# Orders of the engine programs set anew, with three slots for the expert product, four for gated tokens, and joined score products

### Which function is being tuned?

```
h = tok(x, table)                              # (32, 512, 64)
h = h + attn(layernorm(h))                     # q, k, v, gates; scan with running maximum; rms norm
h = h + ffn(layernorm(h))

# ffn(x):
h = rmsnorm(x, ln1_w); q, k = rope(h @ wq.T), rope(h @ wk.T); v = h @ wv.T
att = softmax(where(causal, q @ k.T / 4, -1e30))
x = x + (att @ v) @ wo.T
flat = rmsnorm(x, ln2_w)
weights = normalised top 2 of softmax(flat @ router_w.T)
for e in range(8):
    out = out + weights[:, e:e+1] * ((silu(flat @ w1[e].T) * (flat @ w3[e].T)) @ w2[e].T)
return x + out
```

### Which lines change?

The product hh has three slots instead of two, so VectorE's hh of chunk k waits for the down product of chunk k-3 and no longer of k-2. `xg` has four slots instead of six, so the gated tokens of experts 4 and 5 wait for the h3 products of the first three chunks, those of 6 and 7 for the first six. In the exponent pass, where two or four heads share a bank (query columns from 256 and from 384 on), one product covers two heads, which share their keys. All four lists are set anew. Step names that an engine does nothing for are skipped by it.

```diff
--- before.py
+++ after.py
@@ -17,7 +17,7 @@
 NE, HID = 8, 170
 REST = HID - P
 NCH = NE + NE // 2
-RING = 6
+RING = 4
 NEG = -1.0e30
 LOADS = 24
 CASTS = 6
@@ -145,7 +145,7 @@
         ynT = hnT
         yn = x2[:, :, :].rearrange("p (t b) (h d) -> p t b h d", b=2, h=NH)
         hsq = atm[:, 0, :].rearrange("p (g d) -> p g d", d=D)
-        hh = sb("hh", [P, 2, 2, T])
+        hh = sb("hh", [P, 3, 2, T])
         ot = sb("ot", [P, G, D])
 
 
@@ -171,20 +171,20 @@
 
 
 
-        ORDER = ("x0 b38 x1 a32 m0 b39 b5 m1 a33 x2 f0 b40 c0 a34 m2 m3 c1 m4 c2 m5 d1 m6 x3 d2 m18 b41 g1 x4 x5 "
-            "g2 m19 d3 c3 g3 g4 a35 g7 c4 x6 c5 b6 b7 m7 b8 b9 m8 d4 b10 m11 b11 m9 d5 a36 b12 m10 c6 b13 a37 "
-            "b42 g8 c7 x7 d6 b14 m12 b15 a38 m13 b16 g9 b17 d7 b18 g5 g18 b19 c8 b20 d8 d9 b21 c9 g17 e0 m14 "
-            "g6 m15 b43 b22 c10 g10 d10 g19 c11 e1 e2 g11 d11 c22 b23 g12 e7 c23 q0 e8 e11 b24 m16 b25 m17 "
-            "b26 g13 b27 g14 g15 q1 q2 q3 g16 e12 b28 q4 e3 b29 b30 h0 b31 e4").split()
-
-        READ_ACT = ("b38 m0 m1 b39 b5 c0 b40 b41 g1 a34 c1 c2 c3 g4 c4 g7 a36 c5 m7 m8 m11 m10 c6 m12 g8 c7 g9 g5 c8 "
-            "g18 c9 m15 b22 e0 c10 g17 g10 g19 e1 e7 c22 b23 b24 q0 b25 g12 b26 b27 g14 b28 b29 e3 b30 b31 h0").split()
-
-        READ_DVE = ("x0 x1 a32 a33 x2 g1 c0 m2 g2 c1 m3 m4 m5 c2 x3 x4 x5 m6 m18 c3 m19 a35 c4 x6 a37 b6 b8 b9 b10 "
-            "b11 c5 m9 b12 m12 c6 m13 b13 x7 b14 b16 b17 m14 b18 c7 b19 c8 b20 b21 m15 b43 c9 m16 c10 c11 g6 "
-            "e2 m17 e8 g11 e11 c23 e12 g13 g15 e4 g16 q1 q2 q3").split()
-
-        READ_POOL = ("b38 b39 b40 b41 g2 g3 m5 f0 b42 a37 m13 m14 a38 m16 m17 g15 g16 q2 q4").split()
+        ORDER = ("x0 x1 b38 a32 m0 g1 a33 b39 m1 b5 c0 m2 m3 c1 b40 m4 g2 c2 x2 x3 m5 d1 d2 m6 x4 g3 m18 x5 m19 d3 "
+            "c3 g4 a34 c4 a35 g7 m7 c5 b41 m8 b6 b7 b8 x6 d4 b9 m11 b10 g8 b11 c6 b12 m9 d5 b13 m10 m12 b42 "
+            "c7 b14 g9 b15 b16 b17 d6 x7 b18 c8 b19 g5 b20 d7 d8 b21 a36 c9 e0 b43 g18 m13 e1 m14 g17 g6 b22 "
+            "f0 c10 d9 e2 g10 m15 c11 d10 e7 d11 c22 b23 e8 g19 c23 a37 q0 g11 g12 b24 a38 b25 b26 m16 g13 "
+            "e11 g14 g15 e12 b27 q1 q2 g16 q3 b28 e3 b29 b30 e4 h0 b31 q4 m17").split()
+
+        READ_ACT = ("b38 m0 m1 b39 b5 b40 c0 g1 c1 b41 c2 c3 g4 a34 c4 g7 m7 m8 m11 c5 g8 a36 c6 m10 m12 g9 c7 g5 g18 "
+            "c8 c9 g17 e0 b22 m15 c10 g10 e1 e7 g19 c22 b23 b24 g12 q0 b25 b26 g14 b27 b28 e3 b29 b30 h0 b31").split()
+
+        READ_DVE = ("g1 x0 x1 a32 a33 c0 m2 g2 c1 m3 m4 m5 x2 c2 x3 x4 x5 c3 m6 m18 m19 c4 a35 c5 b6 x6 b8 b9 b10 b11 "
+            "a37 b12 m9 c6 m12 b13 m13 b14 b16 b17 c7 b18 x7 m14 b19 c8 b20 b21 b43 m15 c9 g6 m16 c10 e2 c11 "
+            "e8 m17 g11 g13 e11 c23 q1 g15 e12 g16 e4 q2 q3").split()
+
+        READ_POOL = ("b38 b39 b40 b41 g2 g3 m5 f0 b42 a37 a38 m13 m14 m16 g15 g16 q2 m17 q4").split()
 
 
         MAXIMA = [(f"b{6 + 8 * b + 2 * t + x}", b, t, h, m) for b in range(2) for t in range(NT) for x in range(2)
@@ -446,7 +446,7 @@
 
                 pe.wait_ge(s["hh"], upto("hh", n, j + 1))
                 for b in range(2):
-                    last = mm(obank[D * b:D * b + D, :], w2[:, j, :], hh[:, j % 2, b, :],
+                    last = mm(obank[D * b:D * b + D, :], w2[:, j, :], hh[:, j % 3, b, :],
                               start=j == 0, stop=j == NCH - 1)
                 last.then_inc(s["pe_down"], 1)
 
@@ -591,9 +591,10 @@
                             if u >= 3:
                                 pe.wait_ge(s["pexp"], upto("pexp", n, u - 2))
                             w = T - t * P
-                            for x in range(m):
-                                mm(ering[u % 3][:, x * w:(x + 1) * w], ks[:, b * NKV + (h + x) // 2, t * P:(t + 1) * P],
-                                   qs[:, b * NH + h + x, t * P:T], start=x == 0, stop=False,
+                            both = min(m, 2)
+                            for x in range(0, m, both):
+                                mm(ering[u % 3][:, x * w:(x + both) * w], ks[:, b * NKV + (h + x) // 2, t * P:(t + 1) * P],
+                                   qs[:, b * NH + h + x:b * NH + h + x + both, t * P:T], start=x == 0, stop=False,
                                    skip_group_check=True)
                             ends = ering[u % 3][:, 0:m * w].rearrange("p (h w) -> p h w", w=w)[:, :, 0:P]
                             last = mm(ends, identb[:, :], maskb[:, P:2 * P].unsqueeze(1).to_broadcast([P, m, P]),
@@ -1166,9 +1167,9 @@
 
                         dve.wait_ge(s["silu"], upto("silu", n, k + 1))
                         dve.wait_ge(s["pe_h3"], upto("pe_h3", n, k + 1))
-                        if k >= 2:
-                            dve.wait_ge(s["pe_down"], upto("pe_down", n, k - 1))
-                        tt(out=hh[:, k % 2, :, :], in0=h3pair, in1=sl[:, k % 2, :, :],
+                        if k >= 3:
+                            dve.wait_ge(s["pe_down"], upto("pe_down", n, k - 2))
+                        tt(out=hh[:, k % 3, :, :], in0=h3pair, in1=sl[:, k % 2, :, :],
                            op=ALU.mult).then_inc(s["hh"], 1)
                     if step == "c23":
                         dve.wait_ge(s["pe_moe"], upto("pe_moe", n, NTH[step]))
```

### What does the profiler show before the change?

How to read it: one execution, slowest core, us unless ns; L and a number is a source line. 1 busy time by engine, 2 the same in 40 slices (tenths; PEclk the granted TensorE clock), 3 DMA queues, 4 the chain that set the end, 5 groups by cost and what they waited for, 6 DMA issues and landing times.

```text
span 1519.6 us, 25935 instructions
## 1 busy us (share of the span) xinstructions
PE 1326.9 (87%) x8210; PEld 599.5 (39%) x8272; DVE 1118.3 (74%) x2348; ACT 766.6 (50%) x1191; POOL 669.0 (44%) x1245
## 2 busy tenths in 40 slices
PE   0464777999999999999999999999999999999978
PEld 0233343434444444434343444444443534433322
DVE  2326668788887878788888878788888888857444
ACT  0323546465564737374655646383746565353432
POOL 4457374627364454535272644446353524320000
PEclk9855889999999999999999999999999999999989
DMA  4002030203020110302020201102020202020000
GB/s 123 7 8 50 6 54 2 55 9 55 3 57 6 33 28 8 54 8 54 8 54 1 57 4 43 17 14 48 8 54 8 48 9 47 3 54 9 1 8 7
DMA packets 39908, 42.58 MB, mean 28 GB/s; under 512 B 23040, under 2 KB 33664, under 8 KB 38272
## 3 DMA queue, kind: packets, MB, share of 16 engines
q1 hardware_dynamic: 35760, 37.71, 10.7%
q0 software_dynamic: 4096, 4.20, 3.4%
HBM read 27.87 MB, written 14.02 MB: 28 GB/s over the span
## 4 chain that ended last, share of the span: by engine, by line
PE 60%; DVE 19%; issue 9%; ACT 7%; POOL 3%; DMA 1%; SPq 1%; ACTq 0%; DVEq 0%; POOLq 0%
PE psum L429 55%; PE psum L435 3%; DVE hh L1171 3%; DVE nm L1046 2%; ACT sl L831 2%; ACT pr L795 1%; DVE mext L922 1%; DVE gcum L930 1%; DVE ls L1113 1%; DVE mn L911 1%; DVE xg L1164 1%; DVE mn L934 1%; PE psum L523 1%; DVE kT L905 1%; ACT wexp L727 1%
## 5 line engine op out<-in xcount | busy, mean ns | idle before, releaser
L831 ACT ACTIVATE sl<-psum 128x1024 f32<-128x1024 f32 x192 | 196.5, 1023 | 270.8 <-PE psum L429 260.2
L1171 DVE TENSOR_TENSOR hh<-psum,sl 128x1024 f32<-128x1024 f32 x192 | 234.9, 1224 | 118.4 <-PE psum L429 56.1
L1046 DVE TENSOR_REDUCE nm<-psum 128x1 f32<-128x384 f32 (+3 forms) x352 | 210.9, 638 | 57.2 <-PE psum L429 56.5
L429 PE MATMUL psum<-xh,w 64*128 64x512 f32 x768 | 217.4, 639 | 19.4 <-ACT utok L738 8.4
L429 PE MATMUL psum<-xg,w 64*64 64x512 f32 (+1 forms) x1024 | 207.9, 616 | 8.1 <-DVE hh L1171 7.6
L429 PE MATMUL psum<-hh,w 128*64 128x512 f32 x768 | 197.5, 607 | 1.1 <-DVE hh L1171 1.1
L795 ACT ACTIVATE pr<-psum 128x512 f32<-128x512 f32 (+1 forms) x352 | 171.9, 564 | 39.0 <-PE psum L429 38.3
L429 PE MATMUL psum<-maskb,identb 128*128 128x128 bf16 (+2 forms) x704 | 172.8, 246 | 15.8 <-issue 7.0
L1212 POOL DMA_INDIRECT x<-in_table,idxc x128 | 122.4, 956 | 40.9 <-issue 38.4
L357 POOL TENSOR_TENSOR mt<-mt 128x8 f32<-128x8 f32 (+1 forms) x96 | 19.9, 207 | 248.6 <-DVE mt L346 243.6
L429 PE MATMUL psum<-ks,qs 128*128 128x128 bf16 (+3 forms) x482 | 108.7, 299 | 15.7 <-DVE nm L1046 11.8
(11 more groups left out here) (224 smaller groups left out, 2318.0 us busy)
## 6 DMA issues: line engine op xcount, KB each, us to landing
qs<-qscr SPq DMA_DIRECT2D x32, 256.0 KB
qscr<-qp SPq DMA_DIRECT2D x16, 384.0 KB, 2.5
qs<-qscr SPq DMA_DIRECT2D x32, 128.0 KB
out<-ot SPq DMA_DIRECT2D x32, 128.0 KB, 2.0
kscr<-kp SPq DMA_DIRECT2D x16, 192.0 KB, 2.7
ks<-kscr SPq DMA_DIRECT2D x16, 192.0 KB
x<-in_table,idxc POOLq DMA_INDIRECT x128
ks<-kscr SPq DMA_DIRECT2D x16, 128.0 KB
```

The lines of the kernel that those rows point to most:

```text
L429: return pe.matmul(out, lhsT, rhs, start=start, stop=stop, **k)
L831: act.activation(sl[:, u % 2, :, :], h1pair, ACT.Silu).then_inc(s["silu"], 1)
L1046: dve.tensor_reduce(out=nm[:, t, b * NH + h:b * NH + h + m], in_=sring[u % 2][:, 0:m * w].rearrange("p (h w) -> p h w", w=w), axis=AX, op= ...
L1171: tt(out=hh[:, k % 2, :, :], in0=h3pair, in1=sl[:, k % 2, :, :], op=ALU.mult).then_inc(s["hh"], 1)
```

### How fast was the old version?

| | before |
|---|---|
| time, median of 3 (us) | 1527.16 (1523.28 to 1528.53) |
| profiled execution: time, span (us) | 1521.45, 1519.6 |
| granted TensorE clock, mean | 0.961 |
| TensorE matmul busy | 1326.9 us, 87% |
| VectorE busy | 1118.3 us, 74% |
| ScalarE busy | 766.6 us, 50% |
| GpSimd busy | 669.0 us, 44% |
| chain that ended last | PE 60%, DVE 19%, issue 9%, ACT 7%, POOL 3% |

### What happened to the run time?

Change in run time: -1.7%.

The changed kernel takes 1500.14 us (median of 4, 1497.18 to 1501.38) where the kernel before took 1525.22 us beside it: ratio 0.9833, 95% interval 0.9804 to 0.9863.

The account below looks back on a forecast made before the run. The prediction took TensorE to bound the kernel: three waits total 2.16 us of an 83.2 us period, half counted as 1.0 us, over 16 pairs 16 us, giving 1511 us, range 1490 to 1528.

Parts of the forecast that it names:

- The move that the prediction named for it: Before a score product: VectorE's scans ahead of a router step should stop ScalarE holding up the exponents, a 0.49 us wait.
- The step on the 1.20 us wait: Before the second up product: VectorE gating expert tokens ahead of two attention steps acts on a 1.20 us wait.
- The step between c10 and c11: Before the h3 product of chunk 11: a down product and the router product act on a 0.47 us wait for hh.
- The step on the third slot: Third hh slot: removes VectorE's wait, 22.9 us over 900 us, off the path; it only allows later down products.
- The joined products: Score products of two heads joined into one of 512 columns: little saved, an estimated 0.1 us a period.
- Four xg slots: Gated-token slots cut from six to four: costs nothing where the last four experts' gatings stand in the new order.
- The sum: Over the loop: half of 2.16 us of waits counted, 1.0 us a period, over 16 pairs 16 us.
- The feared loss: The router's late last step on VectorE delays weights, gating and up product 3 us each period: 1540 us; slower 0.17.
- e12: Router's last step, now later on VectorE: could delay weights, first gatings and up product by 3 us a period.

### Why was the prediction right, and where it was not?

The prediction gave 1511 us with 1490 to 1528 and the better odds to faster; it came out at 1500 us, 1.7% faster. The direction was right, and so was TensorE as the engine that bounds the loop. The sum was too small, the reason for the largest wait was wrong, and the third slot was given no price.

**Main cause.** TensorE does the same work in both kernels; what fell is the time it stands idle. A loop period went from 83.18 to 81.35 us, and 1.44 of the 1.83 us are three waits: before the second up product, in step c0 (0.76 us a period), before the h3 product of chunk 11 (0.33), before a score product of the exponent pass (0.36).

The first is a matter of ScalarE's order, and about half of what a period gained. ScalarE now loads the Silu table (1.28 us) and makes the first Silu before it copies the last attention product to yT, where before it first sat idle for 1.22 us for that product. Behind these stands its copy to utok, which empties a bank that c0 needs. With only this swap in the old kernel the wait fell from 1.20 to 0.20 us and the period from 83.18 to 82.16; with only this swapped back in the changed kernel the wait grew from 0.48 to 1.29 us and most periods took 82.18. By the times of all executions the swap was worth 0.5% in the old kernel and 0.8% in the changed one, of 1.7%.

No run tried single moves for the other two, but the runs show which part of the change they need. The wait before the h3 product stayed with the new lists and two hh slots (0.43 us), and with the old lists and three (0.47); it went only with both. The wait before the score product fell as far with the new lists alone as with the whole change (from 5.8 to 2.6 us over nine periods), and stayed at 5.7 with the slots or the joined products alone. The move that the prediction named for it, VectorE's scans (g13) ahead of a step of the router (e11), fits: ScalarE's exponent of g14 waited 2.0 us a period for them before and no longer does. That this move did it is argued, not shown.

The Trainium skill, ScalarE: Activation LUTs, section What ACT_TABLE_LOAD costs, puts the load at about 1.28 us and a drain of about 1.38 us on top. The traces agree with the load (1.28 us); of the drain they show nothing, since Silu starts 0.01 us after the load.

**The step on the 1.20 us wait failed.** The prediction laid it to VectorE and its gating products, which the new order was to put ahead of a32 and a33, the steps that divide the attention by its sums. But the old VectorE list began with x0 x1 a32 a33 as well, so nothing of that was changed. The mark in the trace named the gating product that happened to end last in the period that was read, and c0 does not even need that one; the two that it needs were done 3.2 us earlier. Over nine periods the trace named ScalarE's copy to utok six times, and in a run with the same lists not once. The swap on ScalarE settled it. That the wait fell all the same was luck: the new lists hold a swap that the prediction did not mention. For what is left, 0.48 us, VectorE is what holds c0, 0.22 us after its product of a32. Its list now begins with g1, the mean and centring of a later pair; putting g1 first in the old kernel, on top of the swap, took the traced period from 82.16 back to 83.02 us.

**The step between c10 and c11** was half new. The prediction counted on a down product and the router product there to cover the 0.47 us wait for hh; the old order had a down product in that place too. The new one is the product for which hh must wait when it has two slots, so the move needs the third slot: 0.43 us of wait without it, none with it.

**The step on the third slot had no price.** The prediction called VectorE's wait for hh off the path and said that the slot only allows the later down products. The reading holds: in the old lists, three hh slots with four xg slots took 0.8% longer, and no gain of the slot shows there. But allowing them is the whole point: the new lists with two hh slots took 1611.94 us, 6% slower than before, 88.71 us a period. VectorE's hh of chunk 5 then waits for a down product that stands behind score products, the row maximum waits behind hh, and the next score product waits 2.03 us for that. Neither part gains by itself; together they do.

The Trainium skill, Perfetto Trace Analysis, section Optimization Strategy, says that a gap which repeats on the engine that should be saturated can mean too few buffers. The run of the new lists with two slots agrees: its 2.03 us gap came in each of the nine periods, and it is gone in the changed kernel with three.

**The joined products** were held to be worth 0.1 us a period; alone they gave 0.02 (83.18 to 83.16), and the ratio's interval, 0.9969 to 1.0005, holds no change.

**Four xg slots** were said to cost nothing where the new order has x4 to x7, the gatings of the last four experts. That holds for the new lists, where no idle time before a product of TensorE is put down to xg. In the old ones, x6 waited for a later h3 product in a bank that the score products needed: 0.89 us of idle TensorE each period.

**The sum.** Of 2.16 us of waits the prediction let half come through, 1.0 us a period; 1.44 came through, with 0.4 of smaller gaps, 1.83 in all. Against that it counted 16 periods. Nine loop periods gave 16.4 of the 21.6 us by which the profiled spans differ; the stretch ahead of them gave 1.9 and the one behind them 3.3, so the gain is worth about twelve periods (21.6 by 1.83). The two errors pulled opposite ways: 16 us forecast, 25 by the medians.

**The feared loss** from the router's last step (e12) behind q1 and g15 on VectorE did not come the way it was feared. The weights wT were there at 754.13 us in the changed kernel, and the product of x0, which needs them, began at 757.12 without a wait. But e12 takes some 2 us of VectorE's work between q1 and c0, and the chain of waits runs through VectorE from q1 to the 0.48 us wait. How much of that wait e12 costs was not tried.

### What carries over to other kernels?

Where several waits end within a few tenths of a microsecond, the releaser that a trace names is only the last one by its clock. Counting the names does not settle it: one wait of 1.20 us was put down to ScalarE in six of nine periods of one run and in none of another with the same lists. Look up in the program what the instruction truly needs and when each of these was done, then move one instruction. In engines that work through fixed lists, the number of slots and the order are one decision: a slot that seems idle may be what lets a product stand late, and an instruction that waits for a buffer holds up everything behind it on its engine. A table load is best put where its engine would otherwise be waiting for another.

### What did the runs show of the hardware?

In the run of the new lists with only two hh slots, TensorE stood idle for 2.03 us in each period; some 1.8 us after that wait it fell to half its clock, though it was at work again. Busy time by stretch in that kernel (columns: stretch, us, busy time and count of PE, PEld, DVE, ACT, POOL, granted clock, DMA share, GB/s):

```profile
737.20:741.20 4.00, 2.09 (x16) 0.79 (x13) 1.76 (x3) 0.49 (x1) 3.45 (x4) 1.00 0.33 25
741.30:743.10 1.80, 1.69 (x13) 1.23 (x13) 1.75 (x3) 0.10 (x2) 0.00 (x0) 0.99 0.00 0
743.10:746.30 3.20, 3.20 (x10) 1.24 (x8) 1.37 (x3) 1.74 (x4) 0.00 (x0) 0.50 0.00 0
746.40:760.00 13.60, 13.15 (x89) 6.55 (x89) 10.37 (x26) 4.23 (x6) 5.47 (x23) 1.00 0.00 0
```

From 743.1 to 746.3 us the granted clock is 0.50, that is 1.2 in place of 2.4 GHz, and a gate projection that takes 1.08 us elsewhere takes 2.02:

```profile
743.51 2.02 PE L429 MATMUL psum<-xT,proj 128*128 128x512 f32 x2
```

At half the clock, 3.2 us hold the work of 1.6 us, so by this estimate another 1.6 us of the period is lost beside the wait itself; it is part of the 7.4 us by which this kernel's period (88.71 us) exceeds that of the changed one (81.35). Over the nine periods the kernel before and the changed one stand at a granted clock of 1.00.
